# The last norm's root from logarithm and exponential, ScalarE's tables loaded by hand, and rows of ones issued by ScalarE

## The chip, the core and the metric

The kernel runs on one core of a Trainium2 chip. TensorE multiplies matrices, VectorE, ScalarE and GpSimd work element by element, SyncE (SP) issues transfers; the 16 DMA engines move the data. TensorE's clock has two levels, 1.2 and 2.4 GHz, and the profile shows the granted one as a share (0.50 or 1.00). The metric is the time of one launch in microseconds (us), as the median of several runs.

## The reference

Two layers over x of 2 x 1024 tokens with 128 features. Each layer adds two branches, computed from the same normalized x, to x.

```python
x = L0_attn_x
xn = _layernorm(x, axis=-1)
x = x + _L0_attn_ref(xn, ...) + _L0_ffn_ref(xn, ...)
xn = _layernorm(x, axis=-1)
x = x + _L1_attn_ref(xn, L1_attn_W) + _L1_ffn_ref(xn, ...)

def _layernorm(x, axis=-1, eps=1e-05):
    m = jnp.mean(x, axis=axis, keepdims=True)
    v = jnp.var(x, axis=axis, keepdims=True)
    return (x - m) / jnp.sqrt(v + eps)
```

The first attention has 16 heads with a low-rank key and value path and rotated parts, and a causal softmax. The kernel treats the first feed-forward branch as a second normalization of xn with a gain and an offset. The second attention is linear, with elu(q) + 1 and elu(k) + 1 as features. The second feed-forward branch is a mixture of eight experts, two of them chosen per token by their weights, with Silu, beside one shared expert.

## The kernel before

The program has three blocks, with a barrier of all engines between them. Inside a block each engine has its own instruction stream, written out by hand; semaphores order the streams, and each engine works strictly through its own.

The first block loads the inputs, normalizes x, projects it, rotates, and stores queries and keys, each split into a high and a low part, to two arrays in HBM (q_parts, k_parts).

The second block is the attention. Two heads make a slot, four slots (RING) a unit, and there are four units (NU). SP loads six transfers per slot into the stacks q_st and k_st (function load, line 570). A slot's scores are computed twice. The plain scores (line 815) give the maxima only, which VectorE reduces (lines 726 and 730), TensorE turns and VectorE splits into nmax; the maxima go by transfer into two rows of q_st (function rows, line 579). Against them stand two rows of ones in k_st, so that the second, transposed scores (line 834) have the maximum subtracted by the matmul itself. The rows of ones are the same for every unit and are written once, by eight transfers of 8 KB which SP issues between the loads of unit 0 (line 592). TensorE runs the plain scores of slots 0 and 1, then waits for all ones (s_onek) and for the maxima of slot 0, and starts the transposed scores, four items ahead (LEAD). ScalarE takes the exponential of each item (line 669), GpSimd clears the part above the diagonal, and TensorE sums the values (line 855). In the last unit the output of batch 0 is projected and normalized between the items: VectorE makes the variance (function residual), ScalarE the root (function std, line 460, after step (3, 4), STD_AT), VectorE the reciprocal and the normalized rows xn (function normed, lines 508 and 510), TensorE turns them (line 541), ScalarE copies the turned tiles (function turned).

The third block does the second layer, batch 0 and then batch 1, and in batch 0 the projection and norm of batch 1 (spread, project, residual, std, normed, turn). For each batch, ScalarE's function features takes exponentials of the routing weights and of k and q, copies rwT (line 1006), which SP stores and spreads as own_weight (line 948), and copies kvs (line 1008). Then come ten Silu (line 1017), each behind a pair of gate and up products of TensorE (lines 1183 and 1185). VectorE multiplies (line 1084), GpSimd weighs by own_weight (line 974), TensorE closes with line 1204.

ScalarE evaluates functions from a table set that has to be loaded. In the kernel before no load is written; the compiler puts one ahead of each activation whose function is not in the set that is loaded.

Of the kernel before, what the change touches and what calls it, by code (L numbers as in the profile page):

```python
# [14 lines left out]
P = 128  # L15
# [5 lines left out]
BT = T // P  # L21
# [19 lines left out]
ROWS_AT = 5  # L41
SLOTS = 4
SUM_AT = (1, 3)

F32, F32R, BF16 = mybir.dt.float32, mybir.dt.float32r, mybir.dt.bfloat16
ALU = mybir.AluOpType
# [42 lines left out]
def build(nc, a, out):  # L89
# [5 lines left out]
    with ExitStack() as ctx:  # L95
# [3 lines left out]
        def sem(name):  # L99
            return ctx.enter_context(nc.semaphore(name))  # L100
# [33 lines left out]
        with ExitStack() as ph1:  # L134
# [114 lines left out]
            def _(act):  # L249

                for dst, src in ((ident[:, :], a["ident"]), (w_q[:, :], a["W_q"]), (w_kv[:, :], a["W_kv"]),
                                 (w_kr[:, :], a["W_krope"])):
                    act.dma_start(dst, src).then_inc(s_wa, 16)
                act.wait_ge(s_ve, 1)
                nc.scalar.activation(sd[:, :], rs[:, :], ACT.Sqrt).then_inc(s_sd, 1)
                for tb in range(NB):
# [181 lines left out]
        s_x2T, s_xT2 = sem("xn2_turned"), sem("xnT2")  # L438
        s_xhi, s_xlo = sem("xnT2_hi"), sem("xnT2_lo")
        d3, s_x2r = sem("vector_step3"), sem("residual_added")  # L440
        d3c = [0]

        def load_attended(sp, b):
            for qb in range(2):
# [12 lines left out]

        def std(act, b):
            act.wait_ge(s_ve3, b + 1)
            nc.scalar.activation(sd[:, 0:BT], rs[:, 0:BT], ACT.Sqrt).then_inc(s_sd3, 1)  # L460

        def turned(act, b):
            for n in range(2):
# [41 lines left out]

        def normed(dve, b):
            dve.wait_ge(s_sd3, b + 1)
            step3(dve, nc.vector.reciprocal(rs[:, 0:BT], sd[:, 0:BT]))
            for t in range(BT):
                nc.vector.tensor_scalar(xn[:, b * BT + t, :], res[:, b * BT + t, :], mv[:, t, 0:1], rs[:, t:t + 1],  # L510
                                        ALU.subtract, ALU.mult).then_inc(s_xn2, 1)

        def turned_low(dve, b):
# [32 lines left out]
        with ExitStack() as ph2:  # L546
# [37 lines left out]

            @block.sync
            def _(sp):
                sp.wait_ge(s_init, 1)
                for r in range(RING):
                    load(sp, 0, r)

                    for part in range(2):
                        sp.dma_start(k_st[SR + part:SR + part + 1, r, :, :].bitcast(F32).rearrange("p h (t q) -> p (h t) q", q=P),
                                     ones[:, :].bitcast(F32)).then_inc(s_onek, 16)
                def unit(u, last):
                    for r in range(RING):

# [61 lines left out]

            @block.scalar
            def _(act):  # L660
                def exps(u, k, j):

                    qb, kb, q0 = ITEMS[j]
                    w = (qb + 1) * TB - q0
                    m = k * NI + j
                    act.wait_ge(s_st, u * (RING * NI) + m + 1)

                    act.wait_ge(s_pv, u * (RING * NI) + m + 1)
                    nc.scalar.activation(probs[:, m % NPT, :, 0:w], st_ps[m % 2][:, :, 0:w], ACT.Exp,  # L669
                                         scale=SCALE).then_inc(s_ex, 1)  # L670

                def evacuate(u, k, qb):
                    act.wait_ge(s_pv, u * (RING * NI) + k * NI + (4 if qb == 0 else NI) + NPT)
                    act.wait_ge(s_av[qb], 16 * (u * RING + k + 1))
                    nc.scalar.activation(av[:, qb, :], pv_ps[:, :], ACT.Copy).then_inc(s_pvf, 1)  # L675

                act.wait_ge(s_nl, 1)
                rows(act, 0, 0, 0)
                for j in range(LEAD):
# [219 lines left out]
        with ExitStack() as ph3:  # L899
# [82 lines left out]
            def _(act):  # L982
                def features(b):
# [15 lines left out]
                    for n in range(2):  # L999
                        act.wait_ge(s_mq, 2 * b + n + 1)  # L1000
                        nc.scalar.activation(posq[:, n, :], negq[:, n, :], ACT.Exp).then_inc(s_eq, 1)
                    if b:
                        act.wait_ge(s_wst, 16)
                    for n in range(2):
# [15 lines left out]
                for i in range(NS):  # L1020
                    silu(0, i)
                    if i == 3:
                        std(act, 1)
                    if i == 6:
                        turned(act, 1)
                features(1)
                for i in range(NS):
                    silu(1, i)
# [255 lines left out]
```

## Time and profile before

| | |
|---|---|
| median of 3 runs | 505.74 us (504.52 to 510.53) |
| the profiled execution | 503.21 us, span of its instructions 501.4 us |
| TensorE matmul busy | 432.5 us (86%) |
| VectorE busy | 365.8 us (73%) |
| ScalarE busy | 239.2 us (48%) |
| GpSimd busy | 145.7 us (29%) |
| mean granted clock of TensorE | 0.881 |

The page shows one execution; matmuls are pipelined, so a busy TensorE is not a TensorE at its peak. The idle time of an engine counts only where the engine that sets the end waits for it.

### The profile page before, as it was taken

The numbers are of one execution on the slowest core, as the hardware profiler recorded it, in microseconds if no ns is written. First come the engines' busy times: TensorE is split into PE (matmuls) and PEld (weight loads), VectorE is DVE, ScalarE is ACT, GpSimd is POOL, SyncE is SP. The second block draws the span as 40 slices with busy tenths as digits, with TensorE's granted clock in tenths as the row PEclk, the third lists the DMA queues.
The fourth block names the chain that finished last, engine by engine and source line by source line (L and its number), as shares of the span: only waits on it lengthen the run. The fifth ranks groups of instructions, "written<-read, shape, count | busy, mean of one in ns | idle before, by whom it ended". The sixth has DMA issues, their size and how long they took to land. (4 is left out here: it accounts for less than half of the span.)

```text
span 501.4 us, 6984 instructions
## 1 busy us (share of the span) xinstructions
PE 432.5 (86%) x2248; PEld 249.5 (50%) x2248; DVE 365.8 (73%) x1070; ACT 239.2 (48%) x339; POOL 145.7 (29%) x210
## 2 busy tenths in 40 slices
PE   1968799801989999999999999999999778979994
PEld 1532225400544555555555555555555356858984
DVE  5689998631982878888888888788888837677432
ACT  1322332300015666766677666667566823463320
POOL 0248768524001212222122122121423201160062
PEclk9989855555555999999999999999999977999999
DMA  8518999659980666787555876569101121600711
GB/s 221 152 61 253 316 321 333 225 168 235 224 176 1 137 155 153 163 199 158 151 155 143 200 177 148 152 139 263 67 24 44 43 77 41 169 0 1 173 41 43
DMA packets 39556, 73.94 MB, mean 147 GB/s; under 512 B 7952, under 2 KB 14864, under 8 KB 39520
## 3 DMA queue, kind: packets, MB, share of 16 engines
q1 hardware_dynamic: 37920, 72.85, 55.3%
q10 hardware_dynamic: 1600, 0.64, 0.5%
q8 instruction: 18, 0.29, 0.3%
q14 instruction: 18, 0.15, 0.1%
HBM read 42.67 MB, written 30.47 MB: 146 GB/s over the span
## 5 line engine op out<-in xcount | busy, mean ns | idle before, releaser
L669 ACT ACTIVATE probs<-st_ps 128x1024 f32<-128x1024 f32 x192 | 152.3, 828 | 77.3 <-PE st_ps L834 73.8
L815 PE MATMUL bank<-k_st,q_st 120*128 120x512 f32 (+3 forms) x384 | 138.0, 414 | 25.8 <-DMA k_st<-k_parts 24.6
L726 DVE CUSTOM_DVE_ANT_0 masked_sb<-bank,causal_sb 128x256 f32<-128x256 f32 (+3 forms) x256 | 118.0, 485 | 39.1 <-PE bank L815 38.6
L815 PEld LDWEIGHTS bank<-k_st,q_st 120*128 120x128 f32 x384 | 74.2, 203 | 109.0 <-DVE mx_part L726 46.3
L834 PE MATMUL st_ps<-q_st,k_st 122*128 122x512 f32 (+3 forms) x384 | 109.0, 369 | 7.0 <-ACT probs L669 3.6
L641 POOL TENSOR_SCALAR_AFFINE_SELECT probs<-probs 128x256 f32<-128x256 f32 (+1 forms) x128 | 55.3, 452 | 157.2 <-ACT probs L669 157.2
L730 DVE TENSOR_REDUCE mx_part<-bank 128x1 f32<-128x512 f32 x128 | 87.5, 684 | 12.0 <-PE bank L815 11.9
L855 PE MATMUL bank<-probs,v_st 128*16 128x512 f32 (+3 forms) x768 | 88.2, 509 | 0.0
L834 PEld LDWEIGHTS st_ps<-q_st,k_st 122*128 122x128 f32 x384 | 63.9, 195 | 19.8 <-ACT probs L669 11.0
L273 ACT ACTIVATE rhi<-rot 128x1024 fp32r<-128x1024 f32 x16 | 16.9, 1057 | 53.6 <-POOL rot L245 53.6
L243 POOL TENSOR_TENSOR rot<-prod 128x512 f32<-128x512 f32 x16 | 28.5, 1780 | 33.3 <-DVE prod L348 33.3
L974 POOL TENSOR_TENSOR hid<-own_weight,sil 128x512 f32<-128x512 f32 x16 | 20.4, 1282 | 53.8 <-DVE sil L1084 53.2
L424 PE MATMUL st_ps<-qcT,w_qrp 64*128 64x512 f32 x32 | 28.4, 1037 | 1.4 <-DVE prod L348 1.3
L355 DVE TENSOR_TENSOR rlo<-rot,rhi 128x1024 fp32r<-128x1024 f32 x16 | 22.8, 1426 | 7.5 <-ACT rhi L273 7.5
L855 PEld LDWEIGHTS bank<-probs,v_st 128*16 128x16 f32 x768 | 12.8, 94 | 28.3 <-issue 23.6
L348 DVE TENSOR_TENSOR prod<-st_ps,cos_sb 128x512 f32<-128x512 f32 x32 | 21.7, 679 | 6.1 <-PE st_ps L424 6.1
L245 POOL TENSOR_TENSOR rot<-prod 128x512 f32<-128x512 f32 x16 | 26.1, 1634 | 0.0
L621 POOL COPY v_st<-values 128x128 f32<-128x128 f32 x16 | 4.5, 293 | 73.5 <-PE bank L855 64.3
L675 ACT ACTIVATE av<-bank 128x512 f32<-128x512 f32 x32 | 19.2, 601 | 9.8 <-PE bank L855 7.7
L348 DVE TENSOR_TENSOR prod<-st_ps,sin_sb 128x512 f32<-128x512 f32 x32 | 21.7, 678 | 0.0
L726 DVE DVE_READ_ACCUMULATOR2_ANT mx_part<- 128x1 f32 x256 | 21.0, 82 | 0.0
L424 PE MATMUL st_ps<-xnT,w_krp 128*128 128x512 f32 x32 | 16.3, 639 | 3.4 <-DVE prod L348 3.4
(163 smaller groups left out, 431.0 us busy)
## 6 DMA issues: line engine op xcount, KB each, us to landing
q_st<-q_parts SPq DMA_DIRECT2D x16, 640.0 KB
k_st<-k_parts SPq DMA_DIRECT2D x16, 640.0 KB
attended<-av SPq DMA_DIRECT2D x32, 256.0 KB, 5.8
k_parts<-rhi SPq DMA_DIRECT2D x16, 256.0 KB, 3.3
k_parts<-rlo SPq DMA_DIRECT2D x16, 256.0 KB, 3.4
q_parts<-rhi SPq DMA_DIRECT2D x16, 256.0 KB, 3.1
q_parts<-rlo SPq DMA_DIRECT2D x16, 256.0 KB, 3.2
q_st<-q_parts SPq DMA_DIRECT2D x16, 256.0 KB
```

The costliest lines, as they stand in the source:

```text
L243: pool.tensor_tensor(rot[:, i % 2, 0, :], prod[:, i % 2, 0, :], prod[:, i % 2, 1, :], ALU.subtract).then_inc(s_rot, 1)
L245: pool.tensor_tensor(rot[:, i % 2, 1, :], prod[:, i % 2, 2, :], prod[:, i % 2, 3, :], ALU.add).then_inc(s_rot, 1)
L348: ins = nc.vector.tensor_tensor(prod[:, i % 2, n, :], bank[p][:, :], tab[:, c0:c0 + TB], ALU.mult)
L355: nc.vector.tensor_tensor(rlo[:, i % SLOTS, :, :], rot[:, i % 2, :, :], rhi[:, i % SLOTS, :, :].bitcast(F32), ALU.subtract).then_inc(s_rlo, 1)
L424: ins = nc.tensor.matmul(bank[pair[i % 2][x]][:, :], (w_qrp if q else w_krp)[:, half, x, :], src[:, tb * TB:(tb + 1) * TB], start=True, st ...
L641: pool.affine_select(out=tri, in_=tri, pattern=[[0, 2], [1, v]], compare_op=ALU.is_ge, fill=0.0, base=P - v, channel_multiplier=-1).then_i ...
L669: nc.scalar.activation(probs[:, m % NPT, :, 0:w], st_ps[m % 2][:, :, 0:w], ACT.Exp, scale=SCALE).then_inc(s_ex, 1)
L726: nc.vector.tensor_tensor_reduce(out=masked[:, m % SRING, 0:n], in0=ps[:, 0:n], in1=causal_sb[:, TB - n:TB], scale=1.0, scalar=NEG, op0=AL ...
L730: nc.vector.reduce_max(part, ps[:, 0:n], AX).then_inc(s_tr, 1)
L815: nc.tensor.matmul(s_ps[e % SRING][:, 0:n], q_st[0:SR, k % RING, h, t * P:(t + 1) * P], k_st[0:SR, k % RING, h, c * TB:c * TB + n], start= ...
L834: ins = nc.tensor.matmul(st_ps[m % 2][:, h, 0:w], k_st[0:SM, k % RING, h, kb * P:(kb + 1) * P], q_st[0:SM, k % RING, h, q0:q0 + w], start= ...
L855: ins = nc.tensor.matmul(pv_ps[c:c + VW, q0 - qb * TB:TB], v_st[:, k, kb + i, h, :], probs[:, (m + i) % NPT, h, 0:(qb + 1) * TB - q0], sta ...
```

## The change

The root of the last norm, 1 / sqrt(v + eps), is computed on ScalarE as exp(-0.5 ln(v + eps)), in two activations with a wait between them, and VectorE's reciprocal goes. Ln and Exp are both in one table set, which takes the place of the set that the compiler chose for the exponentials. All table loads are written by hand: the compiler then adds none. There were nine, there are seven. The eight transfers of rows of ones move from SP's stream, where two stood behind the loads of each slot, to the head of ScalarE's stream in the attention block; the wait for the constant (s_init) goes with them.

```diff
--- before.py
+++ after.py
@@ -41,6 +41,7 @@
 ROWS_AT = 5
 SLOTS = 4
 SUM_AT = (1, 3)
+EXP_LN = "natural_log_exp_and_others"
 
 F32, F32R, BF16 = mybir.dt.float32, mybir.dt.float32r, mybir.dt.bfloat16
 ALU = mybir.AluOpType
@@ -251,6 +252,7 @@
                 for dst, src in ((ident[:, :], a["ident"]), (w_q[:, :], a["W_q"]), (w_kv[:, :], a["W_kv"]),
                                  (w_kr[:, :], a["W_krope"])):
                     act.dma_start(dst, src).then_inc(s_wa, 16)
+                act.preload_act_table_set("sqrt_and_others")
                 act.wait_ge(s_ve, 1)
                 nc.scalar.activation(sd[:, :], rs[:, :], ACT.Sqrt).then_inc(s_sd, 1)
                 for tb in range(NB):
@@ -438,7 +440,7 @@
         s_x2T, s_xT2 = sem("xn2_turned"), sem("xnT2")
         s_xhi, s_xlo = sem("xnT2_hi"), sem("xnT2_lo")
         d3, s_x2r = sem("vector_step3"), sem("residual_added")
-        d3c = [0]
+        d3c, s_ln3 = [0], sem("log_var3")
 
         def load_attended(sp, b):
             for qb in range(2):
@@ -457,7 +459,9 @@
 
         def std(act, b):
             act.wait_ge(s_ve3, b + 1)
-            nc.scalar.activation(sd[:, 0:BT], rs[:, 0:BT], ACT.Sqrt).then_inc(s_sd3, 1)
+            nc.scalar.activation(sd[:, 0:BT], rs[:, 0:BT], ACT.Ln).then_inc(s_ln3, 1)
+            act.wait_ge(s_ln3, b + 1)
+            nc.scalar.activation(sd[:, 0:BT], sd[:, 0:BT], ACT.Exp, scale=-0.5).then_inc(s_sd3, 1)
 
         def turned(act, b):
             for n in range(2):
@@ -505,9 +509,8 @@
 
         def normed(dve, b):
             dve.wait_ge(s_sd3, b + 1)
-            step3(dve, nc.vector.reciprocal(rs[:, 0:BT], sd[:, 0:BT]))
             for t in range(BT):
-                nc.vector.tensor_scalar(xn[:, b * BT + t, :], res[:, b * BT + t, :], mv[:, t, 0:1], rs[:, t:t + 1],
+                nc.vector.tensor_scalar(xn[:, b * BT + t, :], res[:, b * BT + t, :], mv[:, t, 0:1], sd[:, t:t + 1],
                                         ALU.subtract, ALU.mult).then_inc(s_xn2, 1)
 
         def turned_low(dve, b):
@@ -584,13 +587,10 @@
 
             @block.sync
             def _(sp):
-                sp.wait_ge(s_init, 1)
-                for r in range(RING):
-                    load(sp, 0, r)
-
-                    for part in range(2):
-                        sp.dma_start(k_st[SR + part:SR + part + 1, r, :, :].bitcast(F32).rearrange("p h (t q) -> p (h t) q", q=P),
-                                     ones[:, :].bitcast(F32)).then_inc(s_onek, 16)
+                load(sp, 0, 0)
+                load(sp, 0, 1)
+                load(sp, 0, 2)
+                load(sp, 0, 3)
                 def unit(u, last):
                     for r in range(RING):
 
@@ -658,6 +658,8 @@
 
             @block.scalar
             def _(act):
+                act.preload_act_table_set(EXP_LN)
+
                 def exps(u, k, j):
 
                     qb, kb, q0 = ITEMS[j]
@@ -674,6 +676,11 @@
                     act.wait_ge(s_av[qb], 16 * (u * RING + k + 1))
                     nc.scalar.activation(av[:, qb, :], pv_ps[:, :], ACT.Copy).then_inc(s_pvf, 1)
 
+                act.wait_ge(s_init, 1)
+                for r in range(RING):
+                    for part in range(2):
+                        act.dma_start(k_st[SR + part:SR + part + 1, r, :, :].bitcast(F32).rearrange("p h (t q) -> p (h t) q", q=P),
+                                      ones[:, :].bitcast(F32)).then_inc(s_onek, 16)
                 act.wait_ge(s_nl, 1)
                 rows(act, 0, 0, 0)
                 for j in range(LEAD):
@@ -999,6 +1006,7 @@
                     for n in range(2):
                         act.wait_ge(s_mq, 2 * b + n + 1)
                         nc.scalar.activation(posq[:, n, :], negq[:, n, :], ACT.Exp).then_inc(s_eq, 1)
+                    act.preload_act_table_set("silu_and_others")
                     if b:
                         act.wait_ge(s_wst, 16)
                     for n in range(2):
@@ -1020,9 +1028,12 @@
                 for i in range(NS):
                     silu(0, i)
                     if i == 3:
+                        act.preload_act_table_set(EXP_LN)
                         std(act, 1)
+                        act.preload_act_table_set("silu_and_others")
                     if i == 6:
                         turned(act, 1)
+                act.preload_act_table_set(EXP_LN)
                 features(1)
                 for i in range(NS):
                     silu(1, i)
```

At the head of the attention block, SP's stream; q_parts and k_parts are the arrays in HBM, and the rows run from the key loads of slot 0 to the query loads of slot 1. Before:

```order
L576 DMA k_st<-k_parts 32x2x1024
L576 DMA k_st<-k_parts 8x2x1024
L576 DMA k_st<-k_parts 80x2x1024
L592 DMA k_st<-ones_sb 1x16x128 x2
L576 DMA q_st<-q_parts 80x2x1024
L576 DMA q_st<-q_parts 32x2x1024
L576 DMA q_st<-q_parts 8x2x1024
```

and after, with line numbers three higher:

```order
L579 DMA k_st<-k_parts 32x2x1024
L579 DMA k_st<-k_parts 8x2x1024
L579 DMA k_st<-k_parts 80x2x1024
L579 DMA q_st<-q_parts 80x2x1024
L579 DMA q_st<-q_parts 32x2x1024
L579 DMA q_st<-q_parts 8x2x1024
```

The two transfers of ones are gone from between the slots; ScalarE's stream shows them at the same place in the program, behind its table load and ahead of the first maxima (nmax):

```order
L659 UNCONDITIONAL_BRANCH
L661 ACT_TABLE_LOAD
L682 DMA k_st<-ones_sb 1x16x128 x8
L585 DMA q_st<-nmax 1x16x128 x2
L671 ACTIVATE probs<-st_ps 128x1024 x2
```

The load stood behind the maxima before; now load and ones stand ahead of them.

In the last unit of the attention, ScalarE's stream around the root of batch 0 (sd) between two exponentials (probs); before:

```order
L675 ACTIVATE av<-bank 128x512
L669 ACTIVATE probs<-st_ps 128x1024
L460 ACT_TABLE_LOAD
L460 ACTIVATE sd<-rs 128x8
L669 ACT_TABLE_LOAD
L669 ACTIVATE probs<-st_ps 128x2x384
```

and after:

```order
L677 ACTIVATE av<-bank 128x512
L671 ACTIVATE probs<-st_ps 128x1024
L462 ACTIVATE sd<-rs 128x8
L464 ACTIVATE sd<-sd 128x8
L671 ACTIVATE probs<-st_ps 128x2x384
```

Both loads are gone, and a second small activation stands behind the first.

In the third block, batch 0, ScalarE's stream from the exponentials of q (posq) to the first Silu (sil); before:

```order
L1001 ACTIVATE posq<-negq 128x512 x2
L1006 ACTIVATE rwT<-st_ps 8x512 x2
L1008 ACTIVATE kvs<-bank 128x129
L1017 ACT_TABLE_LOAD
L1017 ACTIVATE sil<-st_ps 128x512 x2
```

and after:

```order
L1008 ACTIVATE posq<-negq 128x512 x2
L1009 ACT_TABLE_LOAD
L1014 ACTIVATE rwT<-st_ps 8x512 x2
L1016 ACTIVATE kvs<-bank 128x129
L1025 ACTIVATE sil<-st_ps 128x512 x2
```

The load has moved from behind the copy of kvs to ahead of the copies of rwT; batch 1 shows the same.

## Rows read from the trace of the kernel before

**Rows 1.** Stretches of the span: start:end length, engine busy (count), PEclk, DMA share, GB/s.

```profile
148.30:151.20 2.90, 0.03 (x1) 0.03 (x1) 0.96 (x5) 0.00 (x0) 0.00 (x0) 0.50 0.27 101
161.00:388.00 227.00, 226.24 (x1427) 122.00 (x1426) 189.45 (x615) 156.56 (x206) 55.49 (x132) 1.00 0.59 145
```

**Rows 2.** Timeline, TensorE: start, length, engine line operation, tiles, [idle before, releaser].

```profile
151.17 2.07 PE L834 MATMUL st_ps<-q_st,k_st 122*128 122x512 f32 x4 [2.91 <-DMA k_st<-ones_sb]
```

**Rows 3.** Line 592, transfers of ones: issue ns, first and last start; then landing.

```profile
L592 SPq DMA_DIRECT2D k_st<-ones_sb x8: 508/588/2792, 114.2 to 127.2; - x8
...
DMA to landing us min/median/max: 8.5/15.8/23.9
```

**Rows 4.** Tile nmax between 130 and 160 us: issue of the maxima rows and landing.

```profile
L582 ACTq DMA_DIRECT2D q_st<-nmax x2: 604/607/610, 138.9 to 139.5; - x2
...
DMA to landing us min/median/max: 9.6/9.7/9.7
```

**Rows 5.** Timeline of the last unit, around the root of batch 0.

```profile
395.27 1.05 PE L855 MATMUL bank<-probs,v_st 128*16 128x512 f32 x8
396.09 1.28 ACT L460 ACT_TABLE_LOAD   x1
397.17 0.17 DVE L504 TENSOR_SCALAR rs<-mv 128x8 f32<-128x8 f32 x1
397.39 0.21 ACT L460 ACTIVATE sd<-rs 128x8 f32<-128x8 f32 x1
397.61 1.28 ACT L669 ACT_TABLE_LOAD   x1
...
398.91 1.30 ACT L669 ACTIVATE probs<-st_ps 128x768 f32<-128x768 f32 x2
...
400.39 1.91 PE L855 MATMUL bank<-probs,v_st 128*16 128x512 f32 x8
...
402.23 1.45 PE L541 MATMUL bank<-ident_sb,xn 128*128 128x128 f32 x8
```

**Rows 6.** Stretches: two gaps of TensorE and what follows each.

```profile
396.76:399.77 3.01, 0.00 (x0) 0.00 (x1) 2.65 (x16) 2.97 (x5) 0.00 (x0) 0.97 0.00 0
399.77:403.61 3.84, 3.84 (x19) 1.86 (x19) 0.24 (x1) 1.15 (x3) 1.30 (x3) 0.58 0.00 0
...
420.48:422.59 2.11, 0.00 (x1) 0.00 (x1) 1.64 (x5) 1.43 (x5) 0.00 (x0) 1.00 0.00 0
422.59:427.05 4.46, 4.46 (x24) 4.04 (x24) 2.44 (x4) 1.93 (x4) 0.00 (x0) 0.62 0.07 11
```

**Rows 7.** Timeline after the attention, batch 0: load, up product, projection of batch 1.

```profile
427.39 1.28 ACT L1017 ACT_TABLE_LOAD   x1
...
430.01 0.86 PE L1185 MATMUL st_ps<-xnT2r,w_ur 128*128 128x512 f32 x3
...
431.25 2.05 PE L532 MATMUL bank<-w_o,num 128*128 128x128 f32 x16 [0.38 <-DVE num L486]
```

**Rows 8.** The chain that ended last: start, length, what.

```profile
440.15 0.12 DVE rs L508
...
466.66 5.47 DMA own_weight<-turned_weights
```

**Rows 9.** Timeline, batch 1: turns, then load, up product, first weighing.

```profile
444.00 1.10 PE L541 MATMUL bank<-ident_sb,xn 128*128 128x128 f32 x8 [1.88 <-DVE res L1095]
...
470.01 1.28 ACT L1017 ACT_TABLE_LOAD   x1
470.21 0.85 PE L1185 MATMUL st_ps<-xnT2r,w_ur 128*128 128x512 f32 x3
...
476.64 1.29 POOL L974 TENSOR_TENSOR hid<-own_weight,sil 128x512 f32<-128x512 f32 x1 [24.30 <-DVE sil L1084]
```

**Rows 10.** Groups of ScalarE by shape: busy us, mean ns, idle before.

```profile
L669 ACT ACTIVATE probs<-st_ps 128x512 f32<-128x512 f32 x32 | 19.1, 598 | 17.9 <-PE st_ps L834 17.9
...
L1017 ACT ACTIVATE sil<-st_ps 128x512 f32<-128x512 f32 x14 | 8.4, 601 | 10.5 <-PE st_ps L1185 10.4
```

## The prediction

> **What bounds the kernel now.** I read the stretch table first, then the timelines of TensorE and ScalarE at each place that the change touches, then the chain that ended last. From 161 to 388 us TensorE is busy 226.24 of 227 us at full clock, so the attention loop is bound by TensorE: whatever ScalarE does there matters only where TensorE stops for it [rows 1]. The reader should look for those stops. There are three places where the change acts and TensorE waits.
>
> At the start of the attention TensorE stands still from 148.3 to 151.2, and its first transposed scores start at 151.17 on the landing of the rows of ones [rows 1, 2]. The eight transfers of ones are issued by SP between 114.2 and 127.2, each behind the loads of its slot, and land between 8.5 and 23.9 us after issue; the last one, 127.2 + 23.9 = 151.1, is what TensorE waited for [rows 3].
>
> In the last attention unit ScalarE does the root of the norm of batch 0 between exponentials: table load, Sqrt, table load; the next exponential starts at 398.91 [rows 5]. TensorE is idle from 396.76 to 399.77, and behind that gap its granted clock falls to a mean of 0.58 [rows 6].
>
> In the block after the attention a table load of 1.28 us stands at 427.39 between the copy of kvs and the first Silu, and the numerators and the projection of batch 1 follow it [rows 7].
>
> **The change part by part.** Nine table loads become seven: both around the root inside the attention go, the others stay and five of them move.
>
> *Rows of ones.* ScalarE issues the eight transfers right after its first table load, at about 112 to 113.3, some 0.6 us each, as the maxima rows on that queue took [rows 4], so until about 118. They no longer stand behind SP's 24 loads. How long a transfer on ScalarE's queue takes while SP's loads run is shown by the two maxima rows: issued at 138.9 and 139.5, landed after 9.6 and 9.7 us, at 148.5 and 149.2 [rows 4]. By that the last ones land near 118 + 9.7 = 127.7, long before they are wanted, and what ends last is the second maxima row at 149.2. TensorE starts at about 149.3 instead of 151.17: 1.9 us gained. Bounds: TensorE has finished its own work at 148.3 [rows 1], so at most 2.9; if ones or maxima still land with the last of SP's loads, nothing. I take 1.9, because the maxima rows are the same transfer (8 KB, one partition, same queue, same load on the queues). What is moved ahead: SP's loads of slots 1 to 3 issue up to 4 us sooner, but the first scores wait for slot 0, which stands where it stood; the eight small transfers compete with it, at most a few tenths, which I leave at nothing. Behind the ones on ScalarE stand the maxima rows, wanted at 138.9, 20 us later. The 1.9 us pass on whole, since TensorE is without idle behind it.
>
> *The root of batch 0.* ScalarE is free at 396.09. The variance is there at 397.17 + 0.17 = 397.34; Sqrt started at 397.39 and took 0.21 [rows 5]. Now Ln starts at about the same moment, because the first of the two loads was hidden behind VectorE; Exp follows on a wait, 0.21 more with some 0.03 of handing over: the root is ready at 397.84, and the next exponential starts at 397.86 instead of 398.91, 1.05 us gained. No row has a dependent pair on ScalarE; if the handing over took 0.3, 0.8 remains. VectorE loses its reciprocal (it stood between Sqrt and the normalization), so the normalized rows come when they came before; they are wanted only after the value sums, so nothing is late there.
>
> The Trainium skill, "ScalarE: Activation LUTs", section "What ACT_TABLE_LOAD costs", gives 1.28 us for the load and 1.38 for a drain, 2.66 in all. Here the row behind a load starts 0.02 us after its end (397.61 + 1.28, then 398.91), so the trace does not show that drain between the two; by the page two loads off the path would be worth 5.3 us, and the sum would be some 4 us lower.
>
> *The clock behind it.* TensorE's gap shrinks from 3.01 to about 1.96 us. The eight value matmuls behind the gap took 1.91 us at 400.39, the same eight 1.05 at 395.27; the eight turns took 1.45 at 402.23 and 1.10 at 444.00 [rows 5, 9]. That is 0.86 + 0.35 = 1.2 us paid at half clock (1.2 instead of 2.4 GHz). A gap of 2.11 us at 420.48 was also followed by a mean of 0.62 [rows 6]; one of 1.88, ahead of 444.00, was not followed by slower turns [rows 9]. 1.96 lies between and nearer to 1.88, so I take the 1.2; ends 0 and 1.2.
>
> *After the attention, batch 0.* The table for Silu now loads behind the exponentials of q, ahead of the copies of rwT. Silu then follows kvs at 427.39, not 1.28 later. But the gain is mostly lost: VectorE's second product waits for the spread of the reciprocals, and TensorE, in program order, ends the second gate and up pair at 430.01 + 0.86 = 430.87; the projection started at 431.25 [rows 7]. So 0.38 us passes. The load pushed ahead of rwT delays it by 1.3 us, and with it the route weights on SP's queue; for batch 1 the first of them landed at 466.66 + 5.47 = 472.13, and GpSimd's first product started at 476.64, released by VectorE: 4.5 us of cover, which hides 1.3 [rows 8, 9].
>
> *The root of batch 1.* ScalarE still loads a table before and behind it, and does two activations for one. VectorE had 0.12 us of its reciprocal on the chain [rows 8]; that goes. The root is ready about 1 us before VectorE comes to it. Gain 0.12, ends 0 and 0.2.
>
> *The end.* In batch 1 the load ahead of Silu goes from 470.01, but the gate and up pair that Silu reads ends only at 470.21 + 0.85 = 471.06, against 470.01 + 1.28 = 471.29 for the load [rows 9]: 0.23 for that Silu, with TensorE already past it, so I count nothing. The preload in the first block runs where the automatic one ran: nothing.
>
> *Other table for the exponentials.* The trace has no Exp on the new set. A 128x512 Exp took 598 ns and a Silu of that shape, on another set, 601 [rows 10]: nothing, and TensorE is the bound.
>
> **Sum.** 1.9 + 1.05 + 1.2 + 0.38 + 0.12 = 4.65 us. The profiled execution took 503.21 us (span 501.4), so 498.6 for one like it. The median of the runs, 505.74, lies 2.5 above it; from there the sum gives 501.1, my forecast.
>
> **Rivals.** *The ones gain nothing.* The Trainium skill, "DMA: Bandwidth & Descriptors", section "Issuing engines are not separate DMA queues", says that transfers from different engines share the same DMA engines and that another issuer saves only issue time. As a mechanism of this kernel: the maxima rows, issued at 138.9, landed at 149.2, about where SP's last load did, so ScalarE's queue may simply drain with SP's. If all land at 151.1, the first term is 0: 505.74 - 2.75 = 503.0. Against it speaks that the ones would have 30 us, not 10. Chance 0.18.
>
> *The clock does not play along.* The attention starts at a granted clock of 0.50 and runs at 1.00 from 161 us on [rows 1]. If the rise comes no earlier in time than now, the 1.9 us are spent at half clock and half of them, 0.95, is given back; if the clock also falls again behind the gap at 396 us, 1.2 more: 501.1 + 2.15 = 503.25. Chance 0.17. The other way, with the maxima landing before TensorE is done, 1.0 us more is gained: 500.1, and with an earlier rise 499.5; chance 0.1.
>
> *Slower.* ScalarE's transfers are served one at a time between long runs of SP's loads, and the maxima rows stand behind eight ones in the same queue. With a spacing x the tenth transfer lands at 113.9 + 9.6 + 9x; it costs more than the other gains (2.75) bring when that passes 153.9, at x = 3.4 us. At x = 6 it is 177.5, and the kernel takes 505.74 + 26.4 - 2.75 = 529. The two maxima rows landed 0.7 us apart [rows 4], which speaks against it. Chance 0.04.
>
> **Chances and range.** Forecast (500.3 to 502.5) 0.51; rivals 0.18, 0.17, 0.1 and 0.04. The range reaches down by the largest terms (2.9 + 1.05 + 1.2 + 0.6 = 5.75, 500.0) less the 1.2 by which the fastest run lies under the median, and some clock: 498.3. It reaches up by the least terms (0 + 0.8 + 0 + 0 = 0.8, 504.9) and a little of the spread upward (510.53): 506.0. A measurement of this kernel can tell about 2% from no change, 10 us; no sum of terms reaches that. Faster by over 2%: 0.02. Slower: 0.04. Within: 0.94.
>
> **What would show it.** In the changed profile TensorE's first transposed scores should start within 1 us of its last plain ones and be released by the maxima, not by ones; the ones should land before 130 us. In the last unit no table load should stand, and TensorE's gap there should be about 2 us with full clock behind it. Between kvs and the first Silu there should be no load, and the projection should follow the gate and up pair without a gap. GpSimd's first product of batch 1 must still be released by VectorE. If it is released by route weights, or the ones land after 149 us, I am wrong.

## The result and the profile after

The changed kernel took 500.27 us (median of 4 runs, 498.61 to 503.3) against 506.03 us (median of 4 runs, 504.52 to 510.53) for the kernel before: ratio 0.989, interval 0.984 to 0.994, so 5.8 us or 1.1% faster. A second series gave 499.93 us and a ratio of 0.987 (0.981 to 0.993). The profiled execution took 499.59 us with a span of 497.9 us, against 503.21 and 501.4: 3.6 us less. The medians differ by more because the profiled execution of before lay 2.8 us under its median and that of after only 0.7. In what follows the medians hold every run, and the ratios leave out runs more than 1.5% above the fastest of the same kernel.

The start of the attention on TensorE, timeline, columns as in [rows 2]:

```profile
122.91 1.40 PE L822 MATMUL bank<-k_st,q_st 120*128 120x512 f32 x3 [24.67 <-DMA k_st<-k_parts]
...
148.62 2.04 PE L841 MATMUL st_ps<-q_st,k_st 122*128 122x512 f32 x4 [0.59 <-DMA q_st<-nmax]
```

The tile of the ones, ScalarE's issues with first and last start and the landing, and then the same for the maxima between 130 and 160 us; they answer to [rows 3] and [rows 4]:

```profile
L682 ACTq DMA_DIRECT2D k_st<-ones_sb x8: 604/611/611, 111.6 to 116.0; - x8
...
DMA to landing us min/median/max: 5.5/7.3/7.5
```

```profile
L585 ACTq DMA_DIRECT2D q_st<-nmax x2: 510/562/613, 138.7 to 139.2; - x2
...
DMA to landing us min/median/max: 9.2/9.2/9.3
```

The ones are there by 116.0 + 7.5 = 123.5; before it was 151.1. TensorE now waits 0.59 us, and for the maxima. It starts its transposed scores 2.55 us earlier than in [rows 2].

The root of batch 0, timeline of ScalarE, then of TensorE; they answer to [rows 5]:

```profile
392.67 1.05 ACT L671 ACTIVATE probs<-st_ps 128x1024 f32<-128x1024 f32 x1
394.98 0.21 ACT L462 ACTIVATE sd<-rs 128x8 f32<-128x8 f32 x1 [1.27 <-DVE rs L508]
395.22 0.21 ACT L464 ACTIVATE sd<-sd 128x8 f32<-128x8 f32 x1
395.34 1.71 ACT L671 ACTIVATE probs<-st_ps 128x768 f32<-128x768 f32 x3
```

```profile
396.18 0.44 PE L841 MATMUL st_ps<-q_st,k_st 122*128 122x128 f32 x2 [1.79 <-ACT probs L671]
396.56 1.05 PE L862 MATMUL bank<-probs,v_st 128*16 128x512 f32 x8
397.54 1.28 PE L544 MATMUL bank<-ident_sb,xn 128*128 128x128 f32 x8
398.75 1.47 PE L862 MATMUL bank<-probs,v_st 128*16 128x512 f32 x16
```

No load stands there. From Sqrt or Ln to the next exponential it was 398.91 - 397.39 = 1.52 us [rows 5], now 395.34 - 394.98 = 0.36. TensorE's gap shrank from 3.01 to 1.79 us, and in this execution the products behind it ran at full clock (the first eight value products took 1.05 us).

After the attention, batch 0, timelines of ScalarE and TensorE, beside [rows 7]:

```profile
418.99 1.28 ACT L1009 ACT_TABLE_LOAD   x1
420.29 1.06 ACT L1014 ACTIVATE rwT<-st_ps 8x512 f32<-8x512 f32 x2
421.26 0.25 ACT L1016 ACTIVATE kvs<-bank 128x129 f32<-128x129 f32 x1
421.41 0.57 ACT L1025 ACTIVATE sil<-st_ps 128x512 f32<-128x512 f32 x1
```

```profile
421.56 2.05 PE L527 MATMUL bank<-den,spread_sb 128*128 128x128 f32 x16 [0.74 <-ACT kvs L1016]
423.37 0.95 PE L1194 MATMUL st_ps<-xnT2r,w_gr 128*128 128x512 f32 x3
424.16 0.85 PE L1196 MATMUL st_ps<-xnT2r,w_ur 128*128 128x512 f32 x3
424.85 1.95 PE L535 MATMUL bank<-w_o,num 128*128 128x128 f32 x16
```

Silu follows kvs at once, and the projection follows the gate and up pair without a gap. GpSimd's first weighing in batch 1 is still released by VectorE, from the timeline of GpSimd:

```profile
471.51 1.29 POOL L981 TENSOR_TENSOR hid<-own_weight,sil 128x512 f32<-128x512 f32 x1 [25.85 <-DVE sil L1095]
```

It stood at 476.64 [rows 9], so 5.13 us are gained up to here. At the end only 501.4 - 497.9 = 3.5 remain, and the last down product shows where the rest went (timeline of TensorE, the kernel before and then the changed one):

```profile
493.11 4.70 PE L1204 MATMUL bank<-w_d,hid 128*128 128x128 f32 x40 [2.85 <-POOL hid L974]
```

```profile
487.96 6.33 PE L1215 MATMUL bank<-w_d,hid 128*128 128x128 f32 x40 [2.85 <-POOL hid L981]
```

The same 40 products behind the same gap of 2.85 us took 1.63 us longer. The stretches of the changed kernel (columns as in [rows 1]) show the clock there and at one other place, the features of batch 1:

```profile
444.04:447.50 3.46, 3.46 (x23) 3.25 (x24) 1.41 (x5) 0.77 (x2) 1.62 (x2) 0.94 0.02 5
447.50:451.50 4.00, 4.00 (x13) 3.06 (x12) 3.83 (x9) 0.58 (x2) 0.00 (x0) 0.62 0.00 0
451.50:456.00 4.50, 4.50 (x33) 3.78 (x32) 3.62 (x11) 2.50 (x8) 0.00 (x0) 1.00 0.00 0
485.10:487.96 2.86, 0.02 (x1) 0.03 (x1) 1.29 (x2) 0.60 (x1) 2.53 (x2) 1.00 0.00 0
487.96:494.30 6.34, 6.33 (x40) 6.14 (x40) 0.00 (x0) 0.00 (x0) 0.00 (x0) 0.73 0.16 44
```

The granted clock falls to means of 0.62 and 0.73 at places that the kernel before went through at 1.00 (452 to 501.4 us). At the features that costs 1.7 us: the gain was 450.72 - 444.04 = 6.68 us at their start and 457.78 - 452.78 = 5.00 at the first down product behind them.

### The profile page after: what moved, and what is told of

Read it like the earlier page. It is cut to its first block and busy times, and to the rows that moved or that the text cites. A ratio compares the mean times of both kernels' runs of the same rounds, so it can differ in the third digit from the quotient of the medians.

```text
span 497.9 us, 6982 instructions
## 1 busy us (share of the span) xinstructions
PE 433.4 (87%) x2248; PEld 251.1 (50%) x2248; DVE 365.1 (73%) x1068; ACT 237.0 (48%) x339; POOL 145.2 (29%) x210
## 5 line engine op out<-in xcount | busy, mean ns | idle before, releaser
L862 PE MATMUL bank<-probs,v_st 128*16 128x512 f32 (+3 forms) x768 | 87.2, 504 | 0.3 <-ACT av L677 0.3
```

The lines of the kernel that those rows point to most:

```text
L862: ins = nc.tensor.matmul(pv_ps[c:c + VW, q0 - qb * TB:TB], v_st[:, k, kb + i, h, :], probs[:, (m + i) % NPT, h, 0:(qb + 1) * TB - q0], sta ...
```

## The experiments

The theory that I took from these rows (the sizes for the ones and for the Silu load did not hold, as the rows below show): three edits give their gain directly (ones 2.5, root 1.2, Silu load 0.5 us), and TensorE's clock behind short gaps gives or takes one to three us more, differently in each execution. The rivals: that the ones gain nothing because ScalarE's queue drains with SP's; that a table load costs more than its own 1.28 us; and that the clock hangs on the size of the gap, as the prediction had it.

| kernel | median us | ratio to before | interval |
|---|---|---|---|
| changed | 500.27 | 0.989 | 0.984 to 0.994 |
| changed, again | 499.93 | 0.987 | 0.981 to 0.993 |
| changed, ones by SP | 504.84 | 0.994 | 0.990 to 0.998 |
| before, ones by ScalarE | 504.73 | 0.995 | 0.991 to 0.999 |
| changed, Sqrt back | 502.74 | 0.993 | 0.989 to 0.996 |
| changed, Silu load late | 501.79 | 0.990 | 0.984 to 0.995 |
| changed, a load ahead of the root | 502.40 | 0.986 | 0.979 to 0.993 |
| changed, a load behind the root | 501.24 | 0.986 | 0.981 to 0.992 |
| filled at two places | 502.52 | 0.991 | 0.988 to 0.994 |
| filled at four places | 503.08 | 0.993 | 0.989 to 0.997 |
| filled at four, smaller | 497.37 | 0.981 | 0.976 to 0.985 |

Ratios compare with runs of the kernel before on the same chip; its medians there were 506 to 508 us. Where intervals overlap, the text goes by the rows.

### The ones, undone and alone

In the changed kernel, back to SP:

```diff
+                sp.wait_ge(s_init, 1)
+                for r in range(RING):
+                    load(sp, 0, r)
+                    for part in range(2):
+                        sp.dma_start(k_st[SR + part:SR + part + 1, r, :, :]...
-                act.wait_ge(s_init, 1)
-                for r in range(RING):
-                    for part in range(2):
-                        act.dma_start(k_st[SR + part:SR + part + 1, r, :, :]...
```

> The changed kernel with the rows of ones back in SP's stream. Theory: the ones are the last thing that the first transposed scores wait for; TensorE should again stop about 2.9 us, released by the ones, and start them near 151.2 us, and the time should be 2 to 2.6 us above the changed kernel's 500.3, near 502.6, ratio to the kernel before about 0.993. Rival (the gain is chance of the clock, not the ones): the start comes later but the time stays at 500.3. All else of the profile as in the changed kernel.

The second kernel makes the opposite edit alone in the kernel before.

> The kernel before with the rows of ones issued by ScalarE, nothing else: table loads left to the compiler, Sqrt and reciprocal as before. Theory: the ones land 5 to 10 us after issue, TensorE starts its transposed scores near 148.6 us on the maxima, and the time falls by 2 to 2.6 us to about 503.6, ratio about 0.995. Rival (ScalarE's queue drains with SP's, and the gain came from elsewhere): start at 151, ratio 1.000. Second rival (SP's loads of slot 0 come sooner without the ones): the first plain scores start more than 0.5 us sooner.

First transposed scores, ones by SP in the changed kernel, then ones by ScalarE in the kernel before:

```profile
153.37 2.07 PE L839 MATMUL st_ps<-q_st,k_st 122*128 122x512 f32 x4 [4.01 <-DMA k_st<-ones_sb]
```

```profile
150.06 2.04 PE L836 MATMUL st_ps<-q_st,k_st 122*128 122x512 f32 x4 [1.43 <-DMA q_st<-nmax]
```

By SP the last ones land 25.1 us after issue and TensorE waits 4.01 us for them, where 2.9 was expected; by ScalarE they land within 7.9 us and the wait, 1.43 us, is for the maxima. The start at 150.06 is later than the 148.6 expected. In all twelve profiles of this document the wait is for the ones when SP issues them (2.91 and 4.01 us) and for the maxima when ScalarE does (0.59 to 1.59 us in ten profiles): what ends the wait is shown, its size differs from execution to execution. In time the ones alone bring 0.5% (2.4 us) and the rest without them 0.6% (2.9 us), together 5.3 us of the 5.8. By this the ones are about half of the gain and the edits add up, but each of the two ratios is uncertain by 0.4%, about 2 us.

### The loads around the root

Sqrt and VectorE's reciprocal back, with a load by hand on either side and the other edits kept:

```diff
-            nc.scalar.activation(sd[:, 0:BT], rs[:, 0:BT], ACT.Ln).then_inc(s_ln3, 1)
...
+            nc.scalar.activation(sd[:, 0:BT], rs[:, 0:BT], ACT.Sqrt).then_inc(s_sd3, 1)
...
+                                act.preload_act_table_set("sqrt_and_others")
                                 std(act, 0)
+                                act.preload_act_table_set(EXP_LN)
```

> The changed kernel with Sqrt and VectorE's reciprocal back in both norms, a table load by hand ahead of each root and one behind it; ones and the load for Silu as changed. Theory: the exponential behind the root of batch 0 starts about 1.2 us later relative to the one ahead of it, TensorE's gap there is 3.0 us instead of 1.8, and where the clock falls behind it 1.2 us more; time 1.3 to 2.5 us above the changed kernel, about 502, ratio about 0.992. Rival (both loads cost their 1.28 us): 2.6 us on the path there, time 503 or more. Rival (none): 500.3.

Then one needless load in the changed kernel, ahead of the root or behind it:

```diff
+                                act.preload_act_table_set(EXP_LN)
                                 std(act, 0)
```

> The changed kernel with one needless load of the same table set ahead of the root of batch 0. Theory: that load is hidden behind VectorE's variance; the first exponential behind the root starts at most 0.1 us later after the end of the one ahead of it (1.62 us in the changed kernel), and TensorE's gap stays at 1.8 us; time as the changed kernel's. Rival (every load costs its 1.28 us there): 2.9 us between the exponentials, TensorE's gap 3.0.

```diff
                                 std(act, 0)
+                                act.preload_act_table_set(EXP_LN)
```

> The changed kernel with one needless load of the same table set behind the root of batch 0. Theory: this load alone made up the gain of the edit: 1.62 + 1.28 = 2.9 us between the exponentials, TensorE's gap 3.0 to 3.1 us, everything behind it 1.2 to 1.3 us later. Rival (a drain of 1.4 us comes with a load): 4.3 us between the exponentials.

ScalarE with Sqrt back, then with the load ahead, then with the load behind (timelines, other engines left out):

```profile
395.22 0.21 ACT L462 ACTIVATE sd<-rs 128x8 f32<-128x8 f32 x1
395.45 1.28 ACT L702 ACT_TABLE_LOAD   x1
396.74 1.72 ACT L670 ACTIVATE probs<-st_ps 128x768 f32<-128x768 f32 x3
```

```profile
392.60 1.28 ACT L701 ACT_TABLE_LOAD   x1
...
393.90 0.21 ACT L462 ACTIVATE sd<-rs 128x8 f32<-128x8 f32 x1
394.14 0.21 ACT L464 ACTIVATE sd<-sd 128x8 f32<-128x8 f32 x1
394.25 1.28 ACT L671 ACTIVATE probs<-st_ps 128x768 f32<-128x768 f32 x2
```

```profile
396.24 0.21 ACT L464 ACTIVATE sd<-sd 128x8 f32<-128x8 f32 x1
396.46 1.28 ACT L702 ACT_TABLE_LOAD   x1
397.76 1.72 ACT L671 ACTIVATE probs<-st_ps 128x768 f32<-128x768 f32 x3
```

The load ahead is hidden while VectorE makes the variance: from Ln to the next exponential it takes 394.25 - 393.90 = 0.35 us, as in the changed kernel (0.36), and TensorE's gap is 1.83. The load behind costs its whole length: 397.76 - 396.24 = 1.52 us from the second activation to the exponential, against 395.34 - 395.22 = 0.12 without it, and TensorE's gap is 3.24. With Sqrt back the gap is 3.02 us. So the gain of the root is that of one load, 1.2 to 1.4 us, and it is the second one, as the prediction had it. The times of these two kernels do not separate (0.986 both): their runs lie between 495.31 and 504.40 us, far wider than 1.4.

### The Silu load

```diff
-                    act.preload_act_table_set("silu_and_others")
                     if b:
                         act.wait_ge(s_wst, 16)
...
                     nc.scalar.activation(kvs[:, :], bank[0][:, 0:D + 1], ACT.Copy).then_inc(s_KVs, 1)
+                    act.preload_act_table_set("silu_and_others")
```

> The changed kernel with the load of Silu's table behind the copy of kvs instead of ahead of the copies of rwT. Theory: the first Silu of batch 0 comes 1.28 us later after kvs, the projection of batch 1 starts about 0.4 to 0.5 us later against the end of the gate and up pair ahead of it, and the time rises by no more than 0.5 us, too little to measure: ratio as for the changed kernel, 0.989, within 0.003. Rival (the whole load was on the path): 1.3 us more, about 501.6; second rival (the delay of rwT cost more than the load saved): faster than the changed kernel.

Timeline of this kernel, the spread and the projection of batch 1:

```profile
422.78 2.05 PE L527 MATMUL bank<-den,spread_sb 128*128 128x128 f32 x16 [0.37 <-ACT kvs L1015]
...
426.61 2.05 PE L535 MATMUL bank<-w_o,num 128*128 128x128 f32 x16 [0.37 <-DVE num L490]
```

From the spread to the projection it takes 3.83 us, against 3.82 before (431.25 [rows 7], where the spread started at 427.43) and 3.29 in the changed kernel, 0.53 us less. But the spread itself waits 0.74 us for the copy of kvs in the changed kernel and 0.37 us with the load late: ahead of rwT, the load pushes both copies back, and kvs ends the wait. By the rows the move is worth 0.53 - 0.37 = 0.16 us; in time (0.990 against 0.989) it can't be seen.

### The clock: filling TensorE's gaps

If the half clock comes of TensorE's standing still, products put into the gaps should prevent it. The added products go to banks that are free there, and nobody reads them:

```diff
+                def fill(n, dst):
+                    for _ in range(n):
+                        nc.tensor.matmul(bank[dst][:, 0:3 * D], ident[:, :], w_lin[:, :], start=True, stop=True)
...
                 unit(NU - 1, True)
+                fill(8, 2)
...
+                fill(7, 1)
                 down(1, 1, 1)
```

> The changed kernel with matrix products whose result nobody reads, in TensorE's waits at two places: eight products of 384 columns behind the last value sums of the attention, seven ahead of the last down product (2.2 to 2.7 us each place). Theory: the half clock behind these waits follows from TensorE standing still in them and not from the products behind; then the first products of the third block (16 of 8 columns, 8 of 256 and 8 of 256) run at full clock for at least the first 3 us, the last down product takes 4.7 us, and the time falls by 1 to 4 us below the changed kernel's, near 498, ratio near 0.984. Rival (the clock falls whatever is done there): the same half clock as in the changed kernel, ratio 0.989, or slower where the added products are in the way.

The next kernel adds, to these two places, three in the gap behind the root and three ahead of the features of batch 1.

```diff
                             if last and (r, j) == (3, 7):
+                                fill(3, 7)
...
+                pe.wait_ge(s_gated, NS - 2)
+                fill(3, 4)
                 pe.wait_ge(s_gated, NS)
                 features(1)
```

> As the run with products nobody reads at two places, with three more such products each ahead of the last transposed scores of the attention (the wait for the root of batch 0) and ahead of the features of batch 1, about 1 us each. Theory: the clock behind the root of batch 0 stays at full, the value sums there take 1.05 us and not 1.9, and the products of the features of batch 1 run at full clock; 1 to 3 us less than with two places, ratio near 0.981. Rival: no stretch changes, ratio as with two places.

Each `fill` unit took 0.68 us at full clock. Timeline of the kernel with four places:

```profile
396.59 2.10 PE L870 MATMUL bank<-w_lin,ident_sb 128*128 128x384 f32 x6
398.55 0.44 PE L841 MATMUL st_ps<-q_st,k_st 122*128 122x128 f32 x2
398.92 1.05 PE L862 MATMUL bank<-probs,v_st 128*16 128x512 f32 x8
...
402.51 5.43 PE L870 MATMUL st_ps<-w_lin,ident_sb 128*128 128x384 f32 x16
408.39 1.92 PE L1154 MATMUL bank<-w_r,xnT 128*128 128x8 f32 x16 [0.45 <-PEq L549]
```

In this profile the clock held behind all four, but the filling was longer than the gaps: 5.43 us for one of 3.39 at the end of the attention, 4.68 for one of 2.85 ahead of the last down product. The two times, 502.52 and 503.08 us, missed the 498 that was expected of the first and lie above the changed kernel's 500.27 (ratios 0.991 and 0.993 against 0.989, with intervals that overlap). So the counts were cut to two, four, two and four, and the changed kernel itself ran beside it:

```diff
-                                fill(3, 7)
+                                fill(2, 7)
...
-                fill(8, 2)
+                fill(4, 2)
...
-                fill(3, 4)
+                fill(2, 4)
...
-                fill(7, 1)
+                fill(4, 1)
```

> The changed kernel with added products of TensorE that nobody reads, at the same four places as e9_keep_busy_4, but fewer: two units of 0.68 us in the gap behind the root (gap 1.79), four at the end of the attention, two ahead of the second batch's features, four ahead of the last down product (gap 2.85). Theory A (half clock comes from TensorE standing still, and the sizes of e9 gave back what the clock brought): the clock stays at 1.00 behind all four places, the third block starts within 0.5 us of where it starts in the changed kernel (403.6 from its span's start, shifted by what the start differs), the last down products start within 0.5 us of their time and take 4.6 instead of 6.3; e9's 503.1 less some 4.5 gives 498.5, ratio about 0.984, 2 to 3 us below the changed kernel of this series. Theory B (the smaller filling no longer keeps the clock): half clock behind one or more of the places, time as the changed kernel within 1 us.

> The changed kernel once more, as the mark for e10 in the same series. Ratio to before 0.989 within 0.004; about 501 us. If half clock falls at random behind the gaps, its profile shows other stretches of low clock than 402 to 413, 447 to 451 and 488 to 492; if it hangs on the program alone, the same ones.

The last down product, in the smaller filling and then in the changed kernel again:

```profile
483.02 2.74 PE L1228 MATMUL bank<-w_lin,ident_sb 128*128 128x384 f32 x8
486.04 4.70 PE L1222 MATMUL bank<-w_d,hid 128*128 128x128 f32 x40 [0.27 <-POOL hid L988]
```

```profile
487.13 7.53 PE L1215 MATMUL bank<-w_d,hid 128*128 128x128 f32 x40 [2.85 <-POOL hid L981]
```

497.37 us (496.03 to 498.53) against 499.93 (lowest 499.09): all six runs of the filled kernel are below all of the changed one. Of the 3.9 us between the two spans (494.3 and 498.2), 487.13 - 486.04 = 1.1 stand ahead of the last down product and 7.53 - 4.70 = 2.8 in it. The expectation was met, except that half clock was not gone everywhere: the clock still fell at 405 to 410 us, behind the filled gap at the end of the attention, of which 0.61 us was left, and at 416 to 420 us, behind a gap that was not filled. This kernel is faster than before by 1.9% (0.976 to 0.985), the best that was run.

The changed kernel's second profile also answers the other question: it had low clock at 397 to 401, 404 to 412 and 486 to 494 us, the first one at 402 to 413, 447 to 451 and 488 to 492. The program is the same. Behind the root, where the first profile had full clock, the second shows this:

```profile
395.84 0.44 PE L841 MATMUL st_ps<-q_st,k_st 122*128 122x128 f32 x2 [1.82 <-ACT probs L671]
396.21 1.05 PE L862 MATMUL bank<-probs,v_st 128*16 128x512 f32 x8
397.19 1.74 PE L544 MATMUL bank<-ident_sb,xn 128*128 128x128 f32 x8
398.86 2.46 PE L862 MATMUL bank<-probs,v_st 128*16 128x512 f32 x16
```

The first eight value products still took 1.05 us, but the turns and the last sixteen value products were slowed (1.28 and 1.47 us in the first profile). So the table gives, behind the root, the whole stretch from the start of the last transposed scores to the end of the attention's value products: 4.04 us in the first profile at a mean granted clock of 1.00, 5.48 in the second at 0.69. What each profile shows behind three gaps, in us, unfilled kernels first:

| kernel | gap at root, stretch behind it | features of batch 1, first eight products | last down |
|---|---|---|---|
| before | 3.01, 5.31 | 1.97 | 4.70 |
| changed | 1.79, 4.04 | 2.53 | 6.33 |
| changed, again | 1.82, 5.48 | 1.97 | 7.53 |
| ones by SP | 1.79, 5.42 | 3.45 | 4.70 |
| before, ones by ScalarE | 3.01, 6.45 | 2.93 | 6.19 |
| Sqrt back | 3.02, 5.47 | 3.64 | 4.70 |
| Silu load late | 1.79, 5.44 | 1.97 | 4.70 |
| load ahead | 1.83, 5.34 | 3.76 | 6.14 |
| load behind | 3.24, 5.48 | 3.76 | 6.05 |
| filled at two | 1.83, 5.41 | 2.50 | 4.63, filled |
| filled at four | 4.03, filled | 1.97, filled | 4.63, filled |
| filled, smaller | 0.53 left, 4.03, filled | 1.97, filled | 4.70, filled |

Unfilled, 21 of 29 entries are slowed (9 of 10 behind the root, 7 of 10 at the features, 5 of 9 at the last down); filled, none of seven, in three profiles. The size of the gap does not sort the column of the root: behind 1.79 us the clock held once and fell twice.

## Why the prediction came out as it did

The time was inside the range and near the forecast: 501.1 forecast, 500.27 and 499.93 measured; from the profiled execution 498.6 forecast, 499.59 measured. But the ratio's interval allows a gain of 3.2 to 8.1 us, and the sum holds a step that failed and terms of other sizes than forecast; that it came so near is in part luck, since two executions of one program differ by more than 1 us at a single place through the clock.

**Rows of ones.** The mechanism was right: the ones land at 123.5, the maxima end the wait. Forecast 1.9, measured 2.55 at the start. Of this 0.24 was there at the first plain scores (122.91 instead of 123.15), which the runs do not tie to the edit: they start anywhere from 122.17 to 125.59 in the kernels where ScalarE issues the ones. TensorE's wait shrank by 2.91 - 0.59 = 2.32 us here, since the maxima landed after 9.2 us instead of the 9.7 I took over. When the same program ran again they took up to 10.1, the wait was 1.36 and 1.55 us were gained: the forecast lies between two executions. In the first one the full clock also came sooner: the eight value products at 164.55 before are at 161.50 now, 3.05 us earlier. By the last unit 2.36 is left (value products at 395.27 against 392.91); of the 0.69 lost on the way, 0.31 is a wait for ScalarE's copy of av at 208 us and 0.23 a longer wait for maxima at 351 us (0.55 for 0.32). The rival that the ones gain nothing falls in both kernels that moved them. The Trainium skill, "DMA: Bandwidth & Descriptors", section "Issuing engines are not separate DMA queues", says that another issuer saves only issue time. Here the measurement differs: the eight transfers took 5.5 to 7.5 us from issue to landing by ScalarE and 8.5 to 23.9 by SP behind its loads. It is not the earlier issue alone: in the kernel before, the maxima that ScalarE issued from 138.9 us on were there by 149.2, ahead of the ones that SP had issued at 127.2 and that came at 151.1 [rows 3, 4]. The rival of a slow spacing falls by the same rows; no row gives the 113.9 us that it counts from, and the first issue came at 111.6.

**Root of batch 0.** Forecast 1.05, measured 3.01 - 1.79 = 1.22 in TensorE's gap and 1.52 - 0.36 = 1.16 on ScalarE. What was missed is that the next exponential does not wait for the end of the second activation: it starts 0.12 us after that one's start, by the rows at 395.22 and 395.34, where I had given it 0.23. The handing over between the two is 0.03 us, as assumed. The Trainium skill, "ScalarE: Activation LUTs", section "What ACT_TABLE_LOAD costs", adds a drain of 1.38 us to the load at every switch to a different set. The runs do not show it: with Sqrt back, where the set is switched, the load starts 0.02 us after the root's end, and the exponential 0.01 us after the load's end (395.45 + 1.28, then 396.74). A load of the set that is already there costs the same: put back behind the root, it has the exponential start 1.52 - 0.12 = 1.40 us later than without it, which is the load's 1.28 and the overlap that it ends.

**The clock behind it.** This is the step that failed: "1.96 lies between and nearer to 1.88, so I take the 1.2". In the profile after, 5.31 - 4.04 = 1.27 us are there, but not for that reason: the same program, run again, took 5.48 us behind nearly the same gap, no less than the kernel before. Nor is it made up as forecast: the turns were counted at 0.35 us, but at full clock they took 1.28 us here and not the 1.10 of another place, so 0.17 is theirs. Behind gaps of 1.79 to 1.83 us the clock fell in five of six profiles, behind gaps of 3.01 to 3.24 in all four. A shorter gap did not bring the clock, and the part of the rival that the clock falls again behind the root, at 1.2 us, is what nine of ten unfilled profiles show. I had two gaps to judge from, one followed by low clock and one not, and read a size out of them. The first profile then lost 1.7 us at the features and 1.6 at the last down, places that I had not looked at since the change does nothing there. It won elsewhere: from 414 to 440 us its granted clock was 1.00, where the kernel before had fallen to 0.62 behind a gap [rows 6]. The 3.6 instead of 4.65 us in the profiled pair are the balance. Filling the gaps held the clock in all seven filled entries of the table, and the smaller filling shows it in the time; behind the end of the attention it did not: there the clock fell in two of the three filled kernels (from about 409 and from 405 us), so standing still is not its only cause there. Which executions lose it, and why at one gap and not at the other, is not settled.

**Silu load and reciprocal.** Forecast 0.38, measured 0.53 - 0.37 = 0.16. The 0.53 are the waiting gap of 0.38 and 0.15 more, since the projection now overlaps the pair ahead of it. The 0.37 were put at nothing: the prediction followed the load's delay of rwT to the route weights only, and the copy of kvs, behind rwT on ScalarE, came late for the spread. On the route weights of batch 1 the delay was hidden, as forecast: own_weight's first part, issued at 461.40, needs 5.36 us and lands at 466.76, GpSimd starts at 471.51 for VectorE. For the reciprocal 0.12 was forecast; VectorE's normalized rows of batch 1 come 440.29 - 433.60 = 6.69 us earlier, the projection 431.25 - 424.85 = 6.40, so 0.29, above my bound of 0.2: the chain's row showed only the part of it that was not covered, and the start of the one and of the other were 0.23 apart.

**The other table.** The 192 exponentials keep their mean of 828 ns; nothing, as forecast.

**The balance.** By the rows of the first pair the edits themselves are worth 2.36 + 1.22 + 0.16 + 0.29 = 4.0 us, the 0.24 that the runs do not tie to an edit among them, against 1.9 + 1.05 + 0.38 + 0.12 = 3.45 in the sum. The 1.2 us for the clock is no property of the change.

## What to carry to other kernels

Of two table loads around a small activation, only the one that stands between the result and the next wanted activation costs its length; look first at which of them already lies behind another engine's work. A load that is moved ahead of other work delays that work: follow it to everything that waits behind it on the same engine. A few small transfers that are wanted early belong on a queue without large loads ahead of them, if another engine's queue is idle then. A gain of a microsecond or two is judged by rows at its place: in this kernel TensorE's clock behind idle gaps of 1.4 to 3 us moves the total by as much, and products that nearly fill such gaps brought another 2.6 us.

## What the runs showed that was not expected

ScalarE's queue issues transfers while its table loads. Timeline of the changed kernel:

```profile
111.53 1.28 ACT L661 ACT_TABLE_LOAD   x1 [6.20 <-PEq L135]
111.56 5.08 ACTq L682 DMA_DIRECT2D k_st<-ones_sb  x8
```

The prediction had put the load ahead of the issues, 1.3 us. And the same program, run again, granted TensorE's lower level at other places: at the features of batch 1 the eight products took 2.53 us in one profile and 1.97 in the other, the last down 6.33 and 7.53, with equal gaps (1.41 and 2.85 us) ahead of them.
